# Row maxima of the cross attention: two PSUM banks used in turn, or as one pair

## The edit

PE fills both banks, one matmul each, and signals once; DVE reads 128x1024 in one reduction that writes two maxima per row, and signals once. PE waits for that signal before it fills either bank again. The third tile of a unit, which went ahead of the second half of the scores, now goes behind it, together with the fourth. The semaphore counts follow.

```diff
-        XACC, MAXB, XJOB = bank[4], bank[5:7], bank[7]
+        XACC, MAXB, XJOB = bank[4], psum[:, 5:7], bank[7]
...
-            def max_tile(s, g, i, masked, bias):
+            def max_pair(s, g, i, masked, bias):
...
-                head, t, o = 4 * g + i // NB, i % NB, MAXB[i % 2]
-                pe.wait_ge(m_done, at(s, 16, i + 1))
-                last = nc.tensor.matmul(o, qx[0:XK, head, t * P:(t + 1) * P], kx[0:XK, head, :], start=True,
-                                        stop=not masked)
-                if masked:
-                    last = nc.tensor.matmul(o, identb[:], bias[:, t], start=False, stop=True)
+                head = 4 * g + i // 2
+                pe.wait_ge(m_done, at(s, 8, i + 1))
+                for j in range(2):
+                    t, o = 2 * (i % 2) + j, MAXB[:, j]
+                    last = nc.tensor.matmul(o, qx[0:XK, head, t * P:(t + 1) * P], kx[0:XK, head, :], start=True,
+                                            stop=not masked)
+                    if masked:
+                        last = nc.tensor.matmul(o, identb[:], bias[:, t], start=False, stop=True)
                 last.then_inc(m_ps, 1)
...
                         if maxima:
-                            max_tile(s + 2, (g + 2) % 4, 4 * kb, masked, mb)
-                            max_tile(s + 2, (g + 2) % 4, 4 * kb + 1, masked, mb)
+                            max_pair(s + 2, (g + 2) % 4, 2 * kb, masked, mb)
...
                         cross_values(u, s, g, kb)
-                        if maxima:
-                            max_tile(s + 2, (g + 2) % 4, 4 * kb + 2, masked, mb)
                         if more:
                             cross_scores(u, ng, nk, 1, masked, bias)
                         if maxima:
-                            max_tile(s + 2, (g + 2) % 4, 4 * kb + 3, masked, mb)
+                            max_pair(s + 2, (g + 2) % 4, 2 * kb + 1, masked, mb)
...
-            def max_tile(s, g, i):
-
-                dve.wait_ge(m_ps, at(s, 16, i + 1))
-                vec.tensor_reduce(mx[:, i % NB, 4 * g + i // NB:4 * g + i // NB + 1], MAXB[i % 2], AX.X, ALU.max,
+            def max_pair(s, g, i):
+
+                t, head = 2 * (i % 2), 4 * g + i // 2
+                dve.wait_ge(m_ps, at(s, 8, i + 1))
+                vec.tensor_reduce(mx[:, t:t + 2, head:head + 1].rearrange("p t o -> p (t o)"), MAXB, AX.X, ALU.max,
                                   negate=True).then_inc(m_done, 1)
```

More of the change, by code:

```diff
@@ L693, in cross_start @@
                 for s in range(2):
-                    for i in range(16):
-                        max_tile(s, s, i, masked, mnext)
+                    for i in range(8):
+                        max_pair(s, s, i, masked, mnext)
                     if s == 0:
@@ L1067, in cross_sequence @@
                 pool.wait_ge(x_ps, at(b, 32, FREE + 2))
-                pool.wait_ge(m_ps, at(b, 64, 32))
+                pool.wait_ge(m_ps, at(b, 32, 16))
                 nc.gpsimd.tensor_tensor(mbias[:], mnext, zero[:].rearrange("p (a b) -> p a b", a=1).broadcast_to([P, NB, S]),
@@ L1306, in cross_normalise @@
                                       rstd[:, t:t + 1], ALU.subtract, ALU.mult).then_inc(xn2_ready, 1)
-            def max_tile(s, g, i):
-                dve.wait_ge(m_ps, at(s, 16, i + 1))
-                vec.tensor_reduce(mx[:, i % NB, 4 * g + i // NB:4 * g + i // NB + 1], MAXB[i % 2], AX.X, ALU.max,
+            def max_pair(s, g, i):
+                t, head = 2 * (i % 2), 4 * g + i // 2
+                dve.wait_ge(m_ps, at(s, 8, i + 1))
+                vec.tensor_reduce(mx[:, t:t + 2, head:head + 1].rearrange("p t o -> p (t o)"), MAXB, AX.X, ALU.max,
                                   negate=True).then_inc(m_done, 1)
             def split_maxima(s, g):
-                dve.wait_ge(m_done, at(s, 16, FREE + 16))
+                dve.wait_ge(m_done, at(s, 8, 1 + 8))
                 m = mx[:, :, 4 * g:4 * g + 4]
@@ L1352, in cross_sequence @@
                     if maxima:
-                        max_tile(s + 2, (g + 2) % 4, 4 * kb)
-                        max_tile(s + 2, (g + 2) % 4, 4 * kb + 1)
+                        max_pair(s + 2, (g + 2) % 4, 2 * kb)
                     if (t, EARLY) in jobs.slot:
@@ L1358, in cross_sequence @@
                     if maxima:
-                        max_tile(s + 2, (g + 2) % 4, 4 * kb + 2)
-                        max_tile(s + 2, (g + 2) % 4, 4 * kb + 3)
+                        max_pair(s + 2, (g + 2) % 4, 2 * kb + 1)
                     if (t, LATE) in jobs.slot:
@@ L1414, in _ @@
             vec.nop().then_inc(x_done, 1)
-            vec.nop().then_inc(m_done, FREE)
+            vec.nop().then_inc(m_done, 1)
             vec.memset(mxp[:], 0.0).then_inc(ones_set, 1)
@@ L1427, in _ @@
             for s in range(2):
-                for i in range(16):
-                    max_tile(s, s, i)
+                for i in range(8):
+                    max_pair(s, s, i)
                 if s == 0:
```

## The computation

```python
scores = jnp.einsum('bhqd,bhkd->bhqk', Q, K) / jnp.sqrt(jnp.float32(D_K))
scores = jnp.where(mask == 0, jnp.float32(NEG_INF), scores)
attn = jax.nn.softmax(scores, axis=-1)
x = jnp.einsum('bhqk,bhkd->bhqd', attn, V)
```

## The kernel as it stood

| what | before |
|---|---|
| device time, median of 3 (lowest to highest) | 2081.21 us (2079.39 to 2082.75) |
| the profiled execution: its time / its span | 2080.75 us / 2078.8 us |
| busy PE / DVE / ACT over the span | 1665.9 us (80%) / 1210.7 us (58%) / 902.6 us (43%) |
| row-maximum reductions on DVE (L1311) | 512, 334.3 us in all |
| row-maximum matmuls on PE (L619) | 512, 194.5 us in all |
| mean granted PE clock | 0.912 of full speed |

### One profiled run, no edit

One profiled execution on the slowest core, in us unless ns is written; L12 is line 12 of the kernel. 1 busy time (PEld: TensorE's weight loads), 2 busy tenths in 40 slices (PEclk: granted clock), 3 DMA queues, 4 the chain that ended last, 5 costly groups with the idle time before them and its releaser, 6 DMA issues.

```text
span 2078.8 us, 24007 instructions
## 1 busy us (share of the span) xinstructions
PE 1665.9 (80%) x6752; PEld 703.9 (34%) x6752; DVE 1210.7 (58%) x2221; ACT 902.6 (43%) x1115; POOL 402.8 (19%) x643
## 2 busy tenths in 40 slices
PE   3286888877877788886488888888889868889999
PEld 1122232322222222223123333333333335556666
DVE  3277767767776778573567777777777500022220
ACT  1165565555565555662125554455456600022221
POOL 1202121212121020211632442442432000000000
PEclk9589999999999998997769999999999979999999
DMA  3202020110202020200343332323323036500000
GB/s 126 66 1 66 1 65 2 46 22 17 49 0 67 0 66 0 66 1 0 99 118 103 96 90 85 92 85 97 95 65 86 3 93 153 136 23 20 20 20 21
DMA packets 91353, 117.39 MB, mean 56 GB/s; under 512 B 8417, under 2 KB 82722, under 8 KB 89986
## 3 DMA queue, kind: packets, MB, share of 16 engines
q1 hardware_dynamic: 86146, 105.90, 18.7%
q10 hardware_dynamic: 5120, 10.49, 2.1%
HBM read 82.41 MB, written 33.95 MB: 56 GB/s over the span
## 4 chain that ended last, share of the span: by engine, by line
PE 58%; DVE 17%; issue 9%; ACT 6%; POOL 4%; DMA 4%; SPq 2%; DVEq 1%; ACTq 0%; POOLq 0%
PE psum L526 7%; PE psum L619 5%; PE psum L760 5%; PE psum L769 5%; DVE SS L1209 5%; PE psum L645 5%; PE psum L631 4%; PE psum L496 3%; PE psum L609 3%; PE psum L507 3%; ACT PP L812 3%; PE psum L596 2%; PE psum L539 2%; DVE sq L1227 2%; PE psum L731 2%
## 5 line engine op out<-in xcount | busy, mean ns | idle before, releaser
L1209 DVE SCALAR_TENSOR_TENSOR SS<-psum,cs,G 128x512 f32<-128x512 f32 x512 | 356.3, 739 | 234.5 <-PE psum L539 160.7
L1311 DVE TENSOR_REDUCE mx<-psum 128x1 f32<-128x512 f32 x512 | 334.3, 687 | 114.6 <-PE psum L619 110.7
L526 PE MATMUL psum<-PP,v 128*64 128x512 f32 x1024 | 299.7, 665 | 96.7 <-ACT PP L812 94.3
L812 ACT ACTIVATE PP<-SS 128x1024 f32<-128x1024 f32 x256 | 270.4, 1056 | 193.1 <-DVE SS L1209 190.9
L876 ACT ACTIVATE PP<-psum 128x1024 f32<-128x1024 f32 x256 | 259.7, 1020 | 216.8 <-PE psum L631 200.2
L807 ACT ACTIVATE G<-psum,cs 128x512 f32<-128x512 f32 x256 | 174.8, 683 | 191.7 <-PE psum L516 189.5
L619 PE MATMUL psum<-heads 96*128 96x512 bf16 x512 | 194.5, 413 | 56.9 <-DVE mx L1311 53.5
L631 PE MATMUL psum<-heads 99*128 99x512 bf16 x508 | 159.9, 399 | 13.9 <-issue 12.3
L516 PE MATMUL psum<-heads 128*128 128x512 f16 x256 | 104.8, 409 | 58.7 <-DMA heads<-scr_k 34.4
L645 PE MATMUL psum<-PP,vx 128*32 128x512 f32 x1024 | 143.6, 634 | 5.2 <-ACT PP L876 5.2
L619 PEld LDWEIGHTS psum<-heads 96*128 96x128 bf16 x512 | 51.1, 100 | 243.9 <-DVE mx L1311 195.3
(11 more groups left out here) (186 smaller groups left out, 2049.0 us busy)
## 6 DMA issues: line engine op xcount, KB each, us to landing
scr_xk<-part SPq DMA_DIRECT2D x96, 128.0 KB
heads<-scr_xk SPq DMA_DIRECT2D x32, 384.0 KB, 4.2
heads<-scr_q SPq DMA_DIRECT2D x32, 256.0 KB, 6.4
heads<-scr_k SPq DMA_DIRECT2D x32, 256.0 KB, 7.2
v<-in_mask SPq DMA_DIRECT2D x8, 1024.0 KB, 4.9
scr_k<-part SPq DMA_DIRECT2D x48, 128.0 KB
scr_xq<-part SPq DMA_DIRECT2D x48, 128.0 KB
heads<-scr_xq SPq DMA_DIRECT2D x32, 192.0 KB, 2.9
```

The source lines that it names most:

```text
L526: last = nc.tensor.matmul(ACC[64 * half:64 * half + 64], v1[:, par, kb, h], PP[:, kb % 2, half], start=(kb == 0), stop=(kb == NB - 1))
L812: nc.scalar.activation(PP[:, t % 2, 0:2], SS[:, t % 2], ACT.Exp).then_inc(exp_done, 1)
L1209: vec.scalar_tensor_tensor(SS[:, kb % 2, half], PAIR[kb % 2][half][:], cs[:, half, h:h + 1], G[:, kb % 2], ALU.mult, (ALU.add, ALU.subtrac ...
L1311: vec.tensor_reduce(mx[:, i % NB, 4 * g + i // NB:4 * g + i // NB + 1], MAXB[i % 2], AX.X, ALU.max, negate=True).then_inc(m_done, 1)
```

## On the chip

Run time went up by 3.3%.

The changed kernel takes 2147.7 us (median of 4 runs, 2144.89 to 2152.75) against 2080.3 us for the kernel before (4 runs, 2072.66 to 2082.75): a ratio of 1.0333, with a 95% interval of 1.0299 to 1.0367. It is 67 us slower. The profiled execution of the changed kernel has a span of 2147.2 us.

The account below looks back on a forecast made before the run. TensorE was taken to set the pace in the cross attention. Lost alternation adds 45 us between units and 16 us at the start, 61 together, less 6 for waits already there: 2136 us predicted, between 2108 and 2160.

Parts of the forecast that it names:

- The saving on VectorE: Row-maximum reductions in cross attention: one of 1024 elements takes 1.22 us against 1.29 us for two back to back.
- A pair's cost: From a pair's first matmul: 0.64 us to fill both banks, 1.22 us reduction, 0.06 us handover, 1.92 us together.
- the 0.6 us wait after four transposes: Between units with a short job, TensorE has 1.31 us of work and would stand for about 0.6 us.
- The start: 32 tiles at the stage's start, nothing between them: about 2.4 us a pair against 1.37, sixteen pairs cost 16 us more.
- The two fills: At the stage's start, filling both banks takes about 1.2 us at the lower clock, part of the 2.4 us a pair.
- The step that was too small: Waits between units: ten of a batch's sixteen have short jobs, 6 us a batch, 45 us over seven and a half batches.
- Inside a unit, the values and scores roughly cover the reduction: Between the pairs within a unit, TensorE's other matmuls take about as long as the reduction; no loss was added there.
- The other side: If VectorE's queue sets the pace nearly everywhere, 0.07 us saved on 256 pairs gives about 2063 us; faster: chance 0.08.

## Review

### Why the prediction was right, and which term was too small

The change made the kernel 3.3% slower, 2080.3 to 2147.7 us; 2136 us was predicted, with a range of 2108 to 2160. The direction and the mechanism were right, one term was too small, and two effects weren't foreseen.

- **Main cause.** With two banks in turn, TensorE filled one while VectorE read the other. As one buffer they make fill and reduction follow each other strictly, and wherever TensorE has less than a pair's 1.9 us of other work it stands. In units whose job is a set of transposes, the unit went from 3.28 us, with TensorE busy throughout, to 3.90 us. Runs show it. With the third tile moved and reductions of 512 elements, the kernel took 2098.9 us with a signal for each tile, and 2163.0 us when both engines wait for the whole pair: 64 us for the handshake and what it brings with it. And with the changed kernel's instructions and signals, but a reduction of half the columns (692 ns in place of 1225), it took 2089.4 us, so 58 of the 67 us hang on the length of the reduction.
- **The saving on VectorE** was put at 1.29 to 1.22 us a pair; it measured 1.225 us. It is real: with the same waits for the whole pair, but two reductions of 512 elements, the kernel took 2163 us, some 15 us more than with the wide one. It could not pay for the waits.
- **A pair's cost** was put at 1.92 us from the first matmul to the next fill, and measured 1.91; the 0.6 us wait after four transposes measured 0.6.
- **The start** was put at 2.4 us a pair and 16 us in all; it measured 2.36 us and 13.5 us. The two fills had been put at 1.2 us; back to back they took 1.03.
- **The step that was too small** is the sum over the units: ten waits of 0.6 us in a batch's sixteen units, 6 us a batch and 45 us in all, with 6 us off for waits that were there already. The stage of the units grew by 62 us, and the time from one batch to the next, over five batches, from 79.3 to 88.3 us. TensorE's idle time in the stage grew by 42 us, near the 39 of the sum, but not all by the waits that were foreseen: in the changed kernel's batch from 1286.8 to 1375.4 us eight of the ten short jobs had one. After the four transposes of the split maxima, which are half as long (0.22 us), TensorE stands about 0.8 us and not 0.6, and in the last units without a job about 1 us.
- **Not foreseen: a second hold.** At four of the six turns between batches where GpSimd runs two long operations, VectorE's small instructions, now half a microsecond late, were held by the second one too: TensorE's wait there grew from 4.2 to 7.5 us. With that second hold taken out, the changed kernel took 2139.5 us, a ratio of 1.0271 in place of 1.0333, with intervals that overlap a little.
- **Not foreseen: slower work.** The other 20 us of the stage's growth aren't listed as waits: TensorE was busy 523.4 us in place of 503.8 with the same matmuls, at a mean granted clock of 0.92 in place of 0.94. That the total still came out 12 us from the prediction is in part luck: the rest of the span after the last reduction became 7.4 us shorter, which the sum didn't have, and the start cost less than put.
- **"Inside a unit, the values and scores roughly cover the reduction"** held: the second pair of a plain unit starts right behind the scores. But the order that gives it this cover has a price of its own: with the third tile moved and nothing else changed, the kernel took 2098.9 us against 2078.0. Tiles three and four then reach VectorE together and the second tile of the next unit waits; TensorE's waits didn't grow in sum (53.4 us, 53.5 before), but its granted clock in the stage fell from 0.94 to 0.90.
- **The other side**, VectorE's queue setting the pace nearly everywhere, did not come: VectorE's idle time before the reductions grew from 115 to 205 us.

TensorE's clock isn't the main cause: at a mean granted clock of 0.910 over the run, the changed kernel with some memsets added to VectorE's loop took 2145.7 us, and two executions of the kernel before 2078.8 and 2081.7 us. What stays open is its share within the stage. Matmul pairs right after the longest waits take 1.04 us where others take 0.60, but a matmul's listed end also falls into the busy time ahead of each wait, and no run changed the clock alone.

### What to carry to other kernels

Two buffers in turn and one buffer of twice the size use the same banks, but the second removes the overlap: add fill, reduction and handover, and compare the sum with the other work that the producer has between two fills, unit by unit, since an average hides the short ones. Putting two operations into one saves a fixed cost on the consumer (here 0.07 us a pair), which is worth it only where the consumer sets the pace. Before a queue is shifted by half a microsecond, look what runs beside it at its rare events: an instruction on 128x16 elements cost 3.5 us in place of 0.17 where it arrived too late.

### What the runs showed of the hardware that was not expected

A running GpSimd operation on SBUF holds VectorE's small SBUF instructions until it ends: 3.52 us for 128x16 elements that take 0.17 us alone, beside a GpSimd operation of 3.60 us. In the gap of 0.16 us between two such operations one VectorE instruction passed, and the next was held by the second. Reductions that read PSUM were not held: three of them ran in 2.09 us under the second operation in the kernel before. The Trainium skill, "SBUF — State Buffer", section "SBUF: two separate sides", describes an exclusive lock of the port pair that VectorE and GpSimd share, kept for a whole instruction by whichever starts first, for VectorE instructions with two SBUF inputs (against a GpSimd operation that reads SBUF) or in a mode that uses two ports. By that, the traces agree for the two-input operations: they are held for 3.5 us. The casts were held as long, and in which mode they ran no trace here shows.
